# A hypergraph block: aggregated variances, split first tiles, a second x buffer and an early W1 in the opening

## The diff under test

Means and variances of the layer norms come from one aggregation instruction per tile, and the root takes epsilon as its bias; the reciprocal root has five steps where it had six. The input x has two buffers, and the sums of x and h0 for the first two batches are both GpSimd's. The fillers are 26 and stand behind five events. Tiles 0 and 1 of h0 are split one by one, and incidence is built by tiles between the other work. W1 is scaled earlier, and its low part is VectorE's. GpSimd sums beta times W2 over the four blocks of rows, and one product with ones sums over the partitions. The load of b2 stands behind those of the next batch.

```diff
-    X_STEPS, Z_STEPS, N_STEPS = 11, 11, 5
+    X_STEPS, Z_STEPS, N_STEPS = 8, 8, 5
-    BUSY = 22
+    BUSY = (8, 6, 5, 4, 3)
-        x_in = sb("x_in", [P, T, DIN])
+        x_in = sb("x_in", [P, 2, T, DIN])
...
             load_x(nxt)
+            for q in range(2):
+                load_adj(nxt, q)
             for q in range(2, QUARTERS):
                 sp.wait_ge(inc_ready, QT * (q + 1))
                 transpose_inc(b0, q)
-            for q in range(QUARTERS):
+            for q in range(2, QUARTERS):
                 load_adj(nxt, q)
+            sp.dma_start(b2_row[:, :], b2.to_broadcast([P, DOUT])).then_inc(b2_loaded, 16)
...
             pool.wait_ge(weights_loaded, 32)
-            for ht in range(HT_):
-                last = nc.gpsimd.tensor_copy(beta_cols[:, ht, :], gb[:, 1, ht:ht + 1].to_broadcast([P, P]))
-            last.then_inc(beta_ready, 1)
-            pool.wait_ge(max_here, 1)
-            nc.gpsimd.partition_all_reduce(wall[:, 0:2], wm[:, 0:2], P, RMAX).then_inc(max_all, 1)
-            pool.wait_ge(w_hi, 1)
-            pool.wait_ge(x_step, 2 * X_STEPS)
-            nc.gpsimd.tensor_tensor(w1s[:, :, LO, :], w1f, w1s[:, :, HI, :], ALU.subtract).then_inc(w_ready, 1)
+            pool.wait_ge(w2_loaded, 16)
+            nc.gpsimd.tensor_scalar(beta_w2[:, :], w2f[:, 0, :], gb[:, 1, 0:1], None, ALU.mult).then_inc(beta_ready, 1)
+            for ht in range(1, HT_):
+                nc.gpsimd.tensor_scalar(beta_term[:, ht, :], w2f[:, ht, :], gb[:, 1, ht:ht + 1], None,
+                                        ALU.mult).then_inc(beta_step, 1)
+                pool.wait_ge(beta_step, ht)
+                pool.wait_ge(beta_ready, ht)
+                nc.gpsimd.tensor_tensor(beta_w2[:, :], beta_w2[:, :], beta_term[:, ht, :], ALU.add).then_inc(beta_ready, 1)
+            for i in range(2):
+                pool.wait_ge(max_here, i + 1)
+                nc.gpsimd.partition_all_reduce(wall[:, i:i + 1], wm[:, i:i + 1], P, RMAX).then_inc(max_all, 1)
...
-                pe.wait_ge(x_first, 16)
-                for _ in range(BUSY):
-                    nc.tensor.matmul(acc_ring[:, RING - 1, :], edge[:, 0, HI, 0:P],
-                                     edge[:, 0, :, :], start=True, stop=True)
+                for event, value, times in ((zeros_set, 1, BUSY[0]), (x_first, 16, BUSY[1]), (x_half, 1, BUSY[2]),
+                                            (x_half, X_STEPS - 3, BUSY[3]), (u_ready, 1, BUSY[4])):
+                    pe.wait_ge(event, value)
+                    for _ in range(times):
+                        nc.tensor.matmul(acc_ring[:, RING - 1, :], edge[:, 0, HI, 0:P],
+                                         edge[:, 0, :, :], start=True, stop=True)
...
             def bias_times_w2():
-                for ht in range(HT_):
-                    last = nc.tensor.matmul(acc_ring[:, BIAS_BANK, 0:DOUT], beta_cols[:, ht, :], w2f[:, ht, :],
-                                            start=(ht == 0), stop=(ht == HT_ - 1))
-                last.then_inc(bias_done, 1)
+                pe.wait_ge(beta_ready, HT_)
+                nc.tensor.matmul(acc_ring[:, BIAS_BANK, 0:DOUT], ones[:, :], beta_w2[:, :],
+                                 start=True, stop=True).then_inc(bias_done, 1)
...
+            for t, done in ((0, first_hi), (1, h0_hi)):
+                nc.scalar.activation(u_tile(b0, t), x_in[:, 0, t, :], ACT.Relu, scale=x_ln[:, 4, t:t + 1],
+                                     bias=x_ln[:, 6, t:t + 1]).then_inc(u_ready, 1)
+                act.wait_ge(u_ready, t + 1)
+                copy(h0[:, t, 0:DIN], u_tile(b0, t), scale=H0_SCALE).then_inc(done, 1)
...
             for et in range(T):
                 t1_hi_part(b0, et)
+            act.wait_ge(w1_scale, 5)
+            copy(w1s[:, :, HI, :], w1f, scale=wr[:, 2:3])
+            copy(w1f, w1f, scale=wr[:, 2:3]).then_inc(w_hi, 1)
             root_x(b1_)
             drain_b(b0, 0)
             drain_b(b0, 1)
-            act.wait_ge(w1_scale, 5)
-            copy(w1s[:, :, HI, :], w1f, scale=wr[:, 2:3])
-            copy(w1f, w1f, scale=wr[:, 2:3]).then_inc(w_hi, 1)
...
+            def variance(ln, mv, stat_sem, step_sem, b, steps, ts=slice(0, T)):
                 dve.wait_ge(stat_sem, b.count(T, ts.stop))
+                for t in range(ts.start, ts.stop):
+                    last = V.bn_aggr(mv[:, t, :], stat[:, t, :])
+                last.then_inc(step_sem, 1)
                 dve.wait_ge(step_sem, b.count(steps, 1))
+                V.tensor_scalar(ln[:, 0, ts], mv[:, ts, 1], EPS, None, ALU.add).then_inc(step_sem, 1)
...
-            variance(x_ln, x_stat, x_half, b0, X_STEPS, DIN, lower)
+            variance(x_ln, x_mv, x_stat, x_half, b0, X_STEPS, lower)
             dve.wait_ge(x_loaded, 16)
...
+            x_stat_tile(4)
+            inverse_root(x_ln, x_mv, x_half, b0, X_STEPS, 1.0, lower)
+            x_stat_tile(5)
+            incidence_tile(b0, 0)
+            first_lo(0, first_hi, first_h0)
+            x_stat_tile(6)
+            x_stat_tile(7)
+            incidence_tile(b0, 1)
+            first_lo(1, h0_hi, h0_ready)
+            variance(x_ln, x_mv, x_stat, x_step, b0, X_STEPS, upper)
+            incidence_tile(b0, 2)
             h0_lo(b0, 1)
...
-            for g in range(GROUPS):
-                ts = slice(GT * g, GT * (g + 1))
-                V.tensor_tensor(res[:, 0, ts, :], x_in[:, ts, :], res[:, 0, ts, :], ALU.add).then_inc(x_added, GT)
             dve.wait_ge(w1_loaded, 16)
-            largest(0, w1f)
+            largest(0, w1f).then_inc(max_here, 1)
             for half in range(2):
                 edge_inverse(b0, half)
                 for et in range(T // 2 * half, T // 2 * (half + 1)):
                     t1_lo_part(b0, et)
+            factor(0, w1_scale, 1.0 / (H0_SCALE * PT_SCALE * W_SCALE))
             dve.wait_ge(gamma_w2, 1)
             largest(1, gf).then_inc(max_here, 1)
             split_weights()
+            dve.wait_ge(w_hi, 1)
+            V.tensor_tensor(w1s[:, :, LO, :], w1f, w1s[:, :, HI, :], ALU.subtract).then_inc(w1_ready, 1)
             x_stats(nxt)
-            inverse_root(x_ln, x_step, nxt, X_STEPS, 1.0)
-            factor(0, w1_scale, 1.0 / (H0_SCALE * PT_SCALE * W_SCALE))
+            inverse_root(x_ln, x_mv, x_step, nxt, X_STEPS, 1.0)
             b_lo(b0, 0)
             b_lo(b0, 1)
```

More of the change, by code:

```diff
@@ L132, in hypergraph_block @@
         stat = sb("stat", [P, T, 6])
+        x_mv = sb("x_mean_variance", [P, T, 2])
+        z_mv = sb("z_mean_variance", [P, T, 2])
+        eps = sb("eps", [P, 1])
         x_ln = sb("x_ln", [P, 7, T])
@@ L152, in hypergraph_block @@
         gf = spare[:, HT_ * DOUT:2 * HT_ * DOUT].rearrange("p (h o) -> p h o", o=DOUT)
-        beta_cols = zs[:, 0:2, :, :].rearrange("p r s h -> p (r s h)").bitcast(F32)[:, 0:HT_ * P].rearrange("p (t m) -> p t m", m=P)
+        ones = sb("ones", [P, P])
+        beta_w2 = sb("beta_w2", [P, DOUT])
+        beta_term = sb("beta_term", [P, HT_, DOUT])
         acc_ring = ctx.enter_context(nc.psum_tensor("acc", [P, RING, BANK], F32))
@@ L228, in hypergraph_block @@
         beta_ready = sem("beta_ready")
+        beta_step = sem("beta_step")
         gamma_w2 = sem("gamma_w2")
@@ L232, in hypergraph_block @@
         w_hi = sem("w_hi")
+        w1_ready = sem("w1_ready")
         w_ready = sem("w_ready")
+        eps_set = sem("eps_set")
+        first_hi = sem("first_hi")
+        first_h0 = sem("first_h0")
         x_stat = sem("x_stat")
@@ L284, in load_x @@
             def load_x(b):
[L286 to L290, removed]
+                if 2 <= b.offset <= 3:
+                    sp.wait_ge(x_added, b.count(T, -T))
+                elif b.offset > 3:
+                    sp.wait_ge(res_ready, b.count(T, -T))
+                sp.dma_start(x_in[:, b.slot, :, :], rows(x, b)).then_inc(x_loaded, 16)
             def load_adj(b, q):
@@ L357, in _ @@
             x_rows = rows(x, b0)
-            sp.dma_start(x_in[:, 0:T // 2, :], x_rows[:, 0:T // 2, :]).then_inc(x_first, 16)
-            sp.dma_start(x_in[:, T // 2:T, :], x_rows[:, T // 2:T, :]).then_inc(x_loaded, 16)
+            sp.dma_start(x_in[:, 0, 0:T // 2, :], x_rows[:, 0:T // 2, :]).then_inc(x_first, 16)
+            sp.dma_start(x_in[:, 0, T // 2:T, :], x_rows[:, T // 2:T, :]).then_inc(x_loaded, 16)
             for q in range(QUARTERS):
@@ L366, in _ @@
             sp.dma_start(w2f, w2t.rearrange("(t p) o -> p t o", p=P)).then_inc(w2_loaded, 16)
-            sp.dma_start(b2_row[:, :], b2.to_broadcast([P, DOUT])).then_inc(b2_loaded, 16)
             for q in range(2):
@@ L403, in _ @@
             nc.gpsimd.memset(edge[:, 0, :, :], 0.0).then_inc(zeros_set, 1)
+            nc.gpsimd.memset(eps[:, :], EPS).then_inc(eps_set, 1)
             def add_h0(b):
@@ L407, in add_h0 @@
                     pool.wait_ge(u_ready, b.count(T, t + 1))
-                    nc.gpsimd.tensor_tensor(x_in[:, t, :], x_in[:, t, :], u_tile(b, t), ALU.add).then_inc(x_added, 1)
```

(153 more changed lines are left out.)

3 lines of the change are left out of this document (removed).

## What the kernel has to compute

```python
h = jnp.maximum(_layernorm(x, axis=-1), 0.0)      # x: [8, 1024, 256], W1: 256 -> 512, W2: 512 -> 256

def hypergraph_conv(x, adj, W, b):
    H = (adj != 0).astype(x.dtype)                # [8, 1024, 1024]
    w = adj.reshape(N, -1)[:, :C]                 # the first row of adj
    xw = jnp.einsum('ncd,hd->nch', x, W)
    Dn = 1 / jnp.einsum('nce,ne->nc', H, w)       # 0 where the sum is 0
    Be = 1 / H.sum(axis=1)                        # 0 where the sum is 0
    m = Be[:, :, None] * jnp.einsum('nce,nch->neh', H, xw)
    return Dn[:, :, None] * jnp.einsum('nce,neh->nch', H, m) + b

h = jax.nn.relu(hypergraph_conv(h, adj, W1, b1))
h = layer_norm(h, gamma, beta)
y = x + hypergraph_conv(h, adj, W2, b2)
```

## Baseline

| | |
|---|---|
| median of 3 runs | 635.61 us (634.87 to 636.19) |
| the profiled execution | 635.2 us, span 633.4 us |
| TensorE products busy | 624.0 us (99%) |
| VectorE busy | 498.9 us (79%) |
| ScalarE busy | 290.1 us (46%) |
| GpSimd busy | 109.4 us (17%) |
| chain that ended last | PE 96%, DVE 2%, issue 1%, DMA 1% |

### Profiler output for the unedited kernel

One profiled execution on the slowest core, in us unless ns is written; L12 is line 12 of the kernel. 1 busy time (PEld: TensorE's weight loads), 2 busy tenths in 40 slices (PEclk: granted clock), 3 DMA queues, 4 the chain that ended last, 5 costly groups with the idle time before them and its releaser, 6 DMA issues.

```text
span 633.4 us, 11380 instructions
## 1 busy us (share of the span) xinstructions
PE 624.0 (99%) x4478; PEld 431.3 (68%) x4478; DVE 498.9 (79%) x1189; ACT 290.1 (46%) x540; POOL 109.4 (17%) x133
## 2 busy tenths in 40 slices
PE   6999999999999999999999999999999999999998
PEld 3756678478574776648766586755858468586887
DVE  6899878996689876897968977889778896289632
ACT  4465754563525436363363643535443363225620
POOL 0113129221400304004040040300321022000000
PEclk9999999999999999999999999999999999999999
DMA  8963682049410792009921099012980047000801
GB/s 337 243 260 51 157 296 81 1 122 285 193 34 1 183 310 107 33 1 212 303 85 34 13 231 354 3 33 52 219 329 5 31 99 168 1 1 2 200 1 67
DMA packets 113444, 81.35 MB, mean 128 GB/s; under 512 B 102128, under 2 KB 102768, under 8 KB 108400
## 3 DMA queue, kind: packets, MB, share of 16 engines
q1 hardware_dynamic: 113392, 80.64, 44.5%
HBM read 47.07 MB, written 8.39 MB: 88 GB/s over the span
## 4 chain that ended last, share of the span: by engine, by line
PE 96%; DVE 2%; issue 1%; DMA 1%; ACT 0%; POOL 0%
PE acc L615 15%; PE acc L553 15%; PE acc L596 13%; PE acc L574 13%; PE acc L650 13%; PE acc L531 8%; PE acc L533 8%; PE acc L654 4%; PE acc L632 2%; PE acc L453 1%; PE acc L468 1%; PE acc L470 1%; DMA x_in<-x 1%; DVE edge_means L1117 1%; DVE stat L934 0%
## 5 line engine op out<-in xcount | busy, mean ns | idle before, releaser
L691 ACT ACTIVATE edge_means<-acc,edge_inverse 128x256 f16<-128x256 f32 x128 | 55.1, 472 | 113.6 <-PE acc L615 69.5
L615 PE MATMUL acc<-xw_split,incidence 128*128 128x256 f16 x896 | 99.0, 273 | 0.0
L531 PE MATMUL acc<-h_split,incidence 128*128 128x257 f16 x448 | 98.6, 273 | 0.0
L533 PE MATMUL acc<-h_split,incidence 128*128 128x256 f16 x448 | 98.6, 273 | 0.0
L553 PE MATMUL acc<-incidence_t,edge_means 128*128 128x512 fp8e4 x448 | 97.8, 379 | 0.0
L615 PEld LDWEIGHTS acc<-xw_split,incidence 128*128 128x128 fp8e4 x896 | 87.4, 98 | 11.7 <-DVE xw_split L1060 0.2
L574 PE MATMUL acc<-w_split,pt_split 128*128 128x512 f16 x384 | 84.2, 379 | 1.1 <-POOL w_split L426 1.1
L596 PE MATMUL acc<-w_split,z 128*128 128x256 f16 x768 | 85.2, 273 | 0.0
L650 PE MATMUL acc<-edge_means,incidence_t 128*128 128x512 f16 x384 | 83.9, 379 | 0.0
L415 POOL TENSOR_TENSOR residual<-x_in,b_row 128x256 f32<-128x256 f32 x48 | 40.2, 857 | 251.2 <-DMA out<-residual 251.2
L596 PEld LDWEIGHTS acc<-w_split,z 128*128 128x128 f16 x768 | 74.9, 98 | 9.2
(11 more groups left out here) (112 smaller groups left out, 745.0 us busy)
## 6 DMA issues: line engine op xcount, KB each, us to landing
adj_in<-adj SPq DMA_DIRECT2D x32, 1024.0 KB, 10.2
out<-residual SPq DMA_DIRECT2D x32, 256.0 KB, 2.4
x_in<-x SPq DMA_DIRECT2D x7, 1024.0 KB, 5.4
edge_weights<-adj SPq DMA_DIRECT2D x7, 512.0 KB, 3.7
x_in<-x SPq DMA_DIRECT2D x2, 512.0 KB, 4.6
z<-w1t SPq DMA_DIRECT2D x1, 512.0 KB, 12.4
xw_split<-w2t SPq DMA_DIRECT2D x1, 512.0 KB, 13.1
incidence_t<-incidence SPq DMA_TRANSPOSE x32, 3.3
```

The source lines that it names most:

```text
L531: nc.tensor.matmul(acc[:, 0:ONE + 1], edges(b, ct, et), h0[:, ct, 0:ONE + 1], start=(ct == 0), stop=False)
L533: last = nc.tensor.matmul(acc[:, 0:DIN], edges(b, ct, et), h0[:, ct, LO_AT:HL], start=False, stop=(ct == T - 1))
L615: last = nc.tensor.matmul(acc[:, 0:DOUT], edges(b, ct, et), xw[:, ct, part, :], start=(ct == 0 and part == HI), stop=(ct == T - 1 and part ...
L691: return nc.scalar.activation(o, i, ACT.Copy, **kw)
```

## Forecast, written ahead of the run

TensorE, busy 99% of the span after the opening, was taken as the limit, so opening gains reach the end: 5.0 us from start, product and stage C, less 0.7, makes 4.3; predicted 631.3 us, range 629.8 to 633.6.

## Timing with the edit

The kernel now needs 0.54% more time.

The kernel after takes 639.61 us (639.53 to 639.88, four runs), beside 635.9 us before in the same comparison: a ratio of 1.0054, with a 95% interval of 1.0037 to 1.0071. It is 3.7 us slower, where 4.3 us less was forecast. The profiled execution takes 639.57 us and its span is 637.5 us, 4.1 us longer than before.

A forecast was written before the change was run, and what follows sets the result against it.

The forecast's parts named there:

- The start: Opening, TensorE: splitting only tile 0 before the start brings the first real product from 12.19 to 9.7 us, 2.5 us earlier.
- The product with ones: Opening, beta times W2 on TensorE: one product leaves two passes of eight, about 0.5 us for 1.89, gaining 1.4 us.
- GpSimd's sums have ten microseconds to spare: Opening, GpSimd, beta times W2: its sums for the single product were taken to have ten microseconds of slack.
- W1's early low part: Stage C's 1.1 us wait for GpSimd's low part of W1: built early on VectorE, it is there some 8 us ahead.
- the slow operation: Opening, VectorE: a 2.08 us operation on eight columns, during GpSimd's subtraction, should shrink to about 0.2 us.
- gave back 0.7 us: Stage C: TensorE would come 5 us earlier, nearly full VectorE's stage B low part only about 3, so 0.7 us returns.
- The way to the other side: Strongest slower case: VectorE fails to follow, stage C and next stage A wait 6 us, kernel 637 us; slower given 0.05.

## Afterwards

### Why the prediction was wrong

The main cause of the 3.7 us is GpSimd's sum of beta times W2 over the four blocks. It delayed the reduction over the partitions that W1's scale waits for, and with it all of VectorE's queue. With beta's columns and four products put back, and nothing else, the kernel took 633.88 us and not 639.61. A second, smaller cause is that GpSimd also got the first batch's eight sums of x and h0. With these back on VectorE as well, the kernel took 632.57 us.

**The start was forecast 2.5 us earlier and came 1.97 us earlier.** The first real product moved from 12.19 to 10.22 us. VectorE idled 0.66 us for the first part of the adjacency, which the forecast of 9.7 us left out.

**The product with ones was sized right, but its gain had no place to go.** It takes 0.59 us where four products took 1.89; 0.5 us was forecast, and the 1.4 us between them were counted as gain. When the parts of the first weights were made ahead of VectorE's wait, TensorE still waited 1.49 us behind this product, for the transposed incidence, and began the node degrees at 33.56 us. With the four products back it began them at 33.23 us, without a wait. So in these two executions the shorter product brought nothing forward.

**"GpSimd's sums have ten microseconds to spare" is the step that failed.** It looked at who uses the sums and not at what GpSimd has to do behind them. (Even the product with ones had them only 5.5 us ahead, at 26.0 for 31.53 us.) The sums start when W2 lands, at 19.93 us, and end at 26.0 us, and the reduction then starts at 32.93 us only, 6.92 us later. The profile before showed no such gap: GpSimd was free at 19.6 us, and its reduction waited for data until 30.98 us anyway. When the copies of beta came back, GpSimd was free at 18.6 us and the reduction started at 25.46 us: the gap of 6.8 us moved with the end of GpSimd's earlier work. With the first batch's sums back on VectorE too, it was 5.94 us. The traces have a change of GpSimd's configuration right where the gap begins, at 26.0 us in the kernel after, at 18.8 us with the copies back and at 18.7 us with both back, and no row that fills the gap. The Trainium skill, GPSIMD Engine Reference, section "Instruction dispatch", says that `ModifyPoolConfig` can load new kernel code for GpSimd, that the first call afterwards "additionally pays an IRAM-load of approximately 6 µs", and that no instruction in the profile shows it. The measured 5.9 to 6.9 us agree with that in size and place; that it is this load is not shown by any row here.

**What the late reduction cost.** TensorE waited 4.22 us for the 16-bit parts of the first weights, which stood behind VectorE's wait for the reduction. Its granted clock fell from 1.00 to 0.50 by the end of that wait, and the second half of stage B took 8.64 us and not 7.07. Making those parts ahead of VectorE's wait removed the 4.22 us and the slow products, but stage C then waited for VectorE, the next batch's stage A started at 56.73 us beside 56.90, and the kernel took 641.67 us: the reduction holds back the whole queue, not those parts alone. (That this was 2 us more than the kernel after comes for the most part from a lower clock in stage B of the next batch, where 56 products took 13.95 us and not 12.26.)

**W1's early low part and the slow operation came as forecast.** Stage C's wait of 1.14 us for W1's low part is gone, and VectorE's operation on eight columns took 0.17 us and not 2.08. In the kernel before, that wait followed another gap on GpSimd that no row explains: the subtraction, which stands behind a reduction, had its last input at 39.89 us and started at 42.88 us. The sum up to the next batch's stage A is -1.97 for the start, -1.30 for the product, +4.22 for the wait, +0.10 and +1.57 for slow products, and -1.14 for stage C: +1.48 us, and that stage starts 1.47 us later (56.90 beside 55.43). The forecast gave back 0.7 us because VectorE's low parts would reach stage C late. With both parts of GpSimd's work undone stage C did not wait, and TensorE waited 0.78 us for VectorE ahead of stage B, where it waited 0.22 us before.

**The sums of x and h0 were left out of the forecast.** GpSimd's sixteen sums ran from 61.8 to 73.75 us, and VectorE's short instructions on two inputs took 0.65 us beside them instead of 0.16. That made TensorE wait 2.37 us in stage B of the next batch. With the first batch's eight sums on VectorE again that wait was gone, although the 4.90 us ahead of the node degrees stayed, and the kernel took 638.86 us (637.89 to 640.77). The size is clearer with beta's columns back in both kernels: 633.88 us with the sixteen sums on GpSimd and a second wait of 1.51 us, 632.57 us with eight and no such wait. 1.48 and 2.37 make 3.85 of the 4.02 us by which TensorE's first stage E is late in the kernel after (98.58 beside 94.56); the rest is stage B of the next batch, which takes 1.89 and 12.26 us in two pieces and 13.97 us in one.

**The way to the other side was named wrongly.** It was to be VectorE, filled by W1's low part and the aggregations, at 637 us. VectorE was late, but because it idled 5.59 us for GpSimd's reduction. With both parts of GpSimd's work undone and W1's low part and the aggregations kept, the kernel took 632.57 us, 2.9 us less than before.

### What to carry to other kernels

A helper engine with much idle time is not free where a later instruction on it is waited for: before work goes ahead of that instruction, ask what the engine must still do behind that work. A wait with a known releaser can hide a preparation of several microseconds (5.9 to 6.9 here), which shows only when the data comes first; a row with a long idle time put down to "issue" is where to look. And work moved to GpSimd can be paid by VectorE in the same microseconds.

### What the runs showed of the hardware

- Between GpSimd's last ordinary instruction and its first reduction over the partitions lay 6.92 us, and 6.83 us when that work ended 7.4 us earlier; with the first batch's sums on VectorE as well it was 5.94 us. A second reduction behind the first, with no ordinary instruction between, started when VectorE had its data (2.04 us of idle time, put down to VectorE).
- Beside GpSimd's sums, VectorE's instructions on 128x4 with two tensor inputs went from 0.16 to 0.65 us, while a reciprocal with one input stayed at 0.17 us. A TENSOR_SCALAR on 128x4 with one tensor input went from 0.17 to 0.54 us. Of two TENSOR_TENSOR on 128x512 beside the sums, one took 1.12 us (at 65.37 us) and one 0.68 us (at 69.74 us), which is what one takes without them (at 77.03 us). So what is added varies, and does not grow with the size. The Trainium skill, GPSIMD Engine Reference, section "Key points", says that GpSimd shares its SBUF interfaces with VectorE and that instructions with two SBUF inputs, or in a 2-port mode, contend. The trace agrees for the short instructions with two inputs; in which mode the TENSOR_SCALAR ran, no row shows.
- The contention goes both ways: GpSimd's first product of beta and a block of W2 took 1.79 us beside VectorE's sums of x and h0, and 0.94 us without them.
